# Edge writes of a graph network kernel: GpSimd waits once per unit of eight columns, and ScalarE compares a unit's first key column with the other seven

**Profile.** One profiled execution on the slowest core, in us unless ns is written; L12 is line 12 of the kernel. 1 busy time (PEld: TensorE's weight loads), 2 busy tenths in 40 slices (PEclk: granted clock), 3 DMA queues, 4 the chain that ended last, 5 costly groups with the idle time before them and its releaser, 6 DMA issues. The chain is left out here.

```text
span 2236.4 us, 31462 instructions
## 1 busy us (share of the span) xinstructions
PE 1822.9 (82%) x10221; PEld 1455.4 (65%) x10221; DVE 1340.6 (60%) x3792; ACT 716.1 (32%) x2453; POOL 1036.3 (46%) x913
## 2 busy tenths in 40 slices
PE   1566677688868999497575899999999999996997
PEld 1534365577767777387464667777677767884675
DVE  8777686998987777276335644445432246663444
ACT  0412354355555666261132321112222221112221
POOL 0355675788887777700556523333233334550000
PEclk9587777555668999795698899999999999997999
DMA  9999723422228999690675432222223213321000
GB/s 324 374 366 365 216 30 68 71 2 2 2 2 239 342 346 339 155 292 9 187 209 153 91 112 88 91 98 86 77 92 103 91 71 108 115 102 43 21 15 23
DMA packets 282947, 308.66 MB, mean 138 GB/s; under 512 B 89550, under 2 KB 243954, under 8 KB 282795
## 3 DMA queue, kind: packets, MB, share of 16 engines
q1 hardware_dynamic: 172506, 262.04, 34.9%
q0 software_dynamic: 65504, 14.80, 8.4%
q10 hardware_dynamic: 44784, 29.93, 4.4%
HBM read 179.35 MB, written 127.33 MB: 137 GB/s over the span
## 5 line engine op out<-in xcount | busy, mean ns | idle before, releaser
L517 POOL DMA_INDIRECT adj<-edgeF x391 | 630.4, 1612 | 319.0 <-issue 162.5
L2003 PE MATMUL bank<-hparts,count_ring 128*128 128x512 f32 x1875 | 535.5, 423 | 5.9 <-issue 3.5
L563 POOL CAST count_ring<-xT 128x640 fp32r<-128x640 f16 x375 | 277.5, 740 | 471.5 <-PE bank L2003 435.6
L2003 PEld LDWEIGHTS bank<-hparts,count_ring 128*128 128x128 f32 x1875 | 343.8, 190 | 92.3 <-issue 16.2
L1755 PE MATMUL bank<-rows,xT 128*128 128x256 f32 x1250 | 281.4, 387 | 50.5 <-DVE xT L1137 50.4
L1646 PE MATMUL key_banks<-ident,edgeF 128*128 128x128 f32 x832 | 180.8, 407 | 168.0 <-DVE accF L973 110.5
L1755 PEld LDWEIGHTS bank<-rows,xT 128*128 128x128 f32 x1250 | 240.3, 194 | 91.3 <-DVE xT L1137 55.3
L1646 PEld LDWEIGHTS key_banks<-ident,edgeF 128*128 128x128 f32 x832 | 170.0, 311 | 182.5 <-DVE accF L973 122.8
L973 DVE SCALAR_TENSOR_TENSOR accF<-key_banks,edgeF,oh 128x384 bf16<-128x384 f32 (+7 forms) x272 | 180.5, 725 | 40.9 <-ACT gF L698 24.2
L695 ACT ACTIVATE gF<-key_banks,edgeF 128x1024 bf16<-128x1024 f32 x96 | 101.6, 1109 | 278.5 <-PE bank L1665 205.4
L748 ACT ACTIVATE accF<-hT 128x128 f16<-128x128 f32 x325 | 98.3, 306 | 78.0 <-DMA hT<-adj 78.0
(11 more groups left out here) (437 smaller groups left out, 2989.9 us busy)
## 6 DMA issues: line engine op xcount, KB each, us to landing
adj<-hT SPq DMA_DIRECT2D x25, 3200.0 KB, 29.9
xT<-adj_c SPq DMA_DIRECT2D x75, 800.0 KB, 4.4
hT<-adj SPq DMA_DIRECT2D x65, 640.0 KB
vals<-adj SPq DMA_DIRECT2D x60, 640.0 KB, 9.7
adj_c<-accF ACTq DMA_DIRECT2D x125, 160.0 KB
xs_d<-oh SPq DMA_DIRECT2D x14, 512.0 KB, 4.1
xT<-in_L_ffn_W SPq DMA_DIRECT2D x112, 64.0 KB
accF<-xs_d ACTq DMA_DIRECT2D x56, 128.0 KB, 2.4
```

Of the source, the lines that this page charges most:

```text
L517: pool.indirect_dma_start(adj, bass.IndirectOffsetOnAxis(ap=idx[:, u:u + 1], axis=0), sums[:, u, :], None, compute_op=ALU.add).then_inc(se ...
L563: nc.gpsimd.tensor_copy(count_ring[:, a:b], counts[:, k % 2, a:b]).then_inc(sem("chunks"), 1)
L2003: last = mm(o, count_ring[:, d * P:(d + 1) * P], hparts[:, d, :], start=d == 0, stop=d == T - 1)
```

**Starting point.**

| what | value |
|---|---|
| median of three runs | 2235.89 us (2235.4 to 2238.44) |
| profiled execution, its own time | 2238.2 us |
| its span in the trace | 2236.4 us |
| PE busy | 1822.9 us (82%) |
| DVE busy | 1340.6 us (60%) |
| POOL busy | 1036.3 us (46%) |
| ACT busy | 716.1 us (32%) |
| indirect writes into `adj` (L517) | 391, first at 79.2 us, last at 949.7 us |
| first and last panel product (L1755) | 680.2 us, 1008.6 us |

**Reference program.**

```python
def _scatter_add(tgt, idx, src, axis=0):
    return tgt.at[idx].add(src)
...
edge_index = jnp.stack([src, dst])
xn = _layernorm(x, axis=-1)
# first layer, graph part (src, dst, edge_weight are its values, row and col)
h = x @ weight
msgs = values[:, None] * h[col]
out = jax.ops.segment_sum(msgs, row, num_segments=N_NODES)
```

**Change tried.** It has two parts. First, GpSimd's ring: there is one semaphore per column of a unit instead of three in turn. At the first column of a unit GpSimd waits for columns 0 to 5 of the unit before, at column 6 for column 6 of the unit before and at column 7 for column 7; at columns 1 to 5 it waits for nothing. SyncE's waits for a panel's writes go over the eight semaphores. Second, VectorE compares the first column of a unit only with itself (128 elements instead of 1024); ScalarE does the other seven blocks by a square and a Relu of 896 elements, in `square_first` and `find_first`, and leaves its row sums in `later1`, which VectorE adds in one more small instruction. VectorE's and TensorE's waits for `find_across` move from its end (`cross_ready`) to the end of its squares (`border_read`), where they only need the keys to be read, and VectorE's comparison also waits for `keys_read`, ScalarE's square of the first column. Three small VectorE instructions that divided counts by three fall away.

```diff
             def after_edges(u):
-                sp.wait_ge(sem(f"edges_added{u % 3}"), 16 * (u // 3 + 1))
+                sp.wait_ge(sem(f"edges_added{u % UB}"), 16 * (u // UB + 1))
...
                 for u in range(UB * n, min(UB * (n + 1), EC)):
-                    if u >= 3:
-                        pool.wait_ge(sem(f"edges_added{u % 3}"), 16 * (u // 3))
+                    b = u % UB
+                    if n >= 1:
+                        for c in range(UB - 2) if b == 0 else [b] if b >= UB - 2 else []:
+                            pool.wait_ge(sem(f"edges_added{c}"), 16 * n)
                     pool.indirect_dma_start(adj, bass.IndirectOffsetOnAxis(ap=idx[:, u:u + 1], axis=0),
-                                            sums[:, u, :], None, compute_op=ALU.add).then_inc(sem(f"edges_added{u % 3}"), 16)
+                                            sums[:, u, :], None, compute_op=ALU.add).then_inc(sem(f"edges_added{b}"), 16)
...
                     last = nc.scalar.activation(cross[:, i, b, :], key_banks[:, (n + 1) % 2, :], ACT.Square, bias=Kc[:, u:u + 1], scale=-1.0)
-                link(last)
+                last.then_inc(sem("border_read"), 1)
+                if n + 1 not in ASIDE:
+                    square_first(n + 1)
+                act.wait_ge(sem("border_read"), n + 1)
...
+            def square_first(n):
+                act.wait_ge(sem("keys_spread"), n + 1 + group_of(n))
+                if n >= 2:
+                    act.wait_ge(sem("sums_done"), n - 1)
+                nc.scalar.activation(same_at(n, 0, 1, UB), key_banks[:, n % 2, P:UB * P], ACT.Square, bias=Kc[:, n * UB:n * UB + 1],
+                                     scale=-1.0).then_inc(sem("keys_read"), 1)
+
+            def find_first(n):
+                act.wait_ge(sem("keys_read"), n + 1)
+                if n >= 2:
+                    act.wait_ge(sem("unit_ready"), n - 1)
+                nc.scalar.activation(same_at(n, 0, 1, UB), same_at(n, 0, 1, UB), ACT.Relu, bias=ones[:, 0:1], scale=-1.0,
+                                     accum_out=later1[:, n % 2:n % 2 + 1]).then_inc(sem("first_ready"), 1)
+
             def edge_units(first, end):
+                square_first(first)
+                find_first(first)
                 for n in range(first, min(end, UN - 1)):
                     find_across(n)
+                    if n + 1 < end:
+                        find_first(n + 1)
...
             def find_same(n):
                 dve.wait_ge(sem("keys_spread"), n + 1 + group_of(n))
+                dve.wait_ge(sem("keys_read"), n + 1)
                 if n >= 1:
-                    dve.wait_ge(sem("cross_ready"), n)
+                    dve.wait_ge(sem("border_read"), n)
                 for b in range(UB):
-                    u = n * UB + b
...
+                    u, end = n * UB + b, UB if b else 1
...
             def merge(n):
...
+                dve.wait_ge(sem("first_ready"), n + 1)
+                V.tensor_tensor(later[:, i, 0:1], later[:, i, 0:1], later1[:, i:i + 1], ALU.add)
...
             def merge_unit(n):
                 o = banks[2 + n % 2]
                 pe.wait_ge(sem("same_ready"), n + 1)
+                pe.wait_ge(sem("first_ready"), n + 1)
```

More of the change, by code:

```diff
@@ L177, in gps_kernel @@
         later, later2 = (wB[:, i:i + n].rearrange("p (s b) -> p s b", s=2) for i, n in ((1920, 2 * UB), (1936, 4)))
+        later1 = wB[:, 2042:2044]
         picked = wB[:, 1940:1940 + 2 * UB].rearrange("p (s n) -> p s n", s=2)
@@ L353, in panel_written @@
                 if k < T - 1:
-                    first, others = (sp.value_load(landed[0:1, i, k:k + 1], min_val=16, max_val=16 * ((EC + 2 - i) // 3)) for i in range(2))
+                    most_columns, last_column = (sp.value_load(landed[0:1, i, k:k + 1], min_val=16, max_val=16 * (UN - i)) for i in range(2))
                 else:
[L356 to L359, removed]
+                    most_columns, last_column = 16 * UN, 16 * (UN - 1)
+                for b in range(UB):
+                    sp.wait_ge(sem(f"edges_added{b}"), most_columns if b < UB - 1 else last_column)
             def load_pairs(k):
@@ L968, in find_same @@
                 dve.wait_ge(sem("keys_spread"), n + 1 + group_of(n))
+                dve.wait_ge(sem("keys_read"), n + 1)
                 if n >= 1:
-                    dve.wait_ge(sem("cross_ready"), n)
+                    dve.wait_ge(sem("border_read"), n)
                 for b in range(UB):
-                    u = n * UB + b
-                    last = V.scalar_tensor_tensor(same_at(n, b, b, UB), key_banks[:, n % 2, b * P:UB * P], Kc[:, u:u + 1],
-                                                  order[:, 0:(UB - b) * P], ALU.is_equal, ALU.mult, accum_out=later[:, n % 2, b:b + 1])
+                    u, end = n * UB + b, UB if b else 1
+                    last = V.scalar_tensor_tensor(same_at(n, b, b, end), key_banks[:, n % 2, b * P:end * P], Kc[:, u:u + 1],
+                                                  order[:, 0:(end - b) * P], ALU.is_equal, ALU.mult, accum_out=later[:, n % 2, b:b + 1])
                 last.then_inc(sem("same_ready"), 1)
@@ L1038, in _ @@
             link(V.tensor_scalar(most_i, most_i, 3, None, ALU.logical_shift_right))
-            link(V.scalar_tensor_tensor(most, most_i, 2.0, second, ALU.mult, ALU.add))
-            link(V.tensor_scalar(most_i, most, 2731.0, 700.0, ALU.mult, ALU.add))
-            link(V.tensor_scalar(most_i, most_i, 10, None, ALU.logical_shift_right))
-            V.tensor_copy(most, most_i).then_inc(sem("counted"), 1)
+            V.scalar_tensor_tensor(most, most_i, 2.0, second, ALU.mult, ALU.add).then_inc(sem("counted"), 1)
             dve.wait_ge(sem("turned_counts"), 2)
@@ L1047, in _ @@
             for i in range(2):
-                V.tensor_scalar(landed[0:1, i, :], need, float(16 * ((EC + 2 - i) // 3)), None, ALU.min)
+                V.tensor_scalar(landed[0:1, i, :], need, float(16 * (UN - i)), None, ALU.min)
             link(V.tensor_copy(fewest, banks[1][0:1, 64:64 + T - 1]))
@@ L1641, in spread_keys @@
                     pe.wait_ge(sem("same_ready"), n - 1)
+                    pe.wait_ge(sem("keys_read"), n - 1)
                 if n >= 3:
-                    pe.wait_ge(sem("cross_ready"), n - 2)
+                    pe.wait_ge(sem("border_read"), n - 2)
                 for b in range(UB):
```

**Outcome.** Faster: a run takes 0.89% less time than it did.

The changed kernel takes 2217.35 us (median of four runs, 2216.29 to 2218.7), the kernel before beside it 2237.16 us (2235.4 to 2239.17). The ratio is 0.9911, with a 95% interval from 0.9894 to 0.9929: 20 us faster, where the forecast said 2206 us and 30 us faster. The time lies inside the range that was given, 1 us above the upper end of the forecast's own case (2216). Of the two terms of the sum, the 24 us of GpSimd's run came, though not for the stated reason alone, and the 6 us from an earlier unit 14 did not.

A forecast was written before the change was run, and what follows sets the result against it. The prediction took GpSimd's edge writes, for which the panel products wait, to bound the kernel. 24 us from fewer waits plus 6 us from an earlier unit 14, off the 2235.89 us median, gave 2206 us; range 2192 to 2231.

The forecast's parts named there:

- the forecast's own case: Whole kernel: the main expectation, a time of 2198 to 2216 us, with a chance of 0.64.
- What bounds the kernel: End of the panel products: it hangs on GpSimd's edge writes, about 34 us beyond the panels' own pace.
- The ring's 24 us: GpSimd's edge writes: fewer waits save 19.3 us among panel loads and 4.7 us in other stretches.
- the waits fall to 3/8: GpSimd among panel loads: a wait stays as long but comes once in eight writes, not three; 30.9 us become 11.6.
- An earlier start of the products costs nothing of this: Panel products: the loads that slow GpSimd are as many as before, wherever they start; cost 0 us.
- The six us of unit 14: Start of GpSimd's unbroken run: unit 14 comes 6 us earlier through shorter VectorE comparisons; bounds 0 and 12 us.
- The 1 us charged for unit 10's late start: Units 10 to 13: VectorE's comparison starts 6.9 us later behind ScalarE's exponential, mostly lost already; 1 us net cost.
- The later part as a fixed length: Everything after the panel products end waits for them and was treated as unchanged in length.
- The stage of units 14 to 48: Units fall from 8.6 to 7.5 us each, 30 to 38 us over 35 units, off the path.
- its rival: Units 14 to 48: ScalarE becomes the bound, products start near 680, time 2206 to 2212 us; within the forecast's range.
- serial writes: GpSimd's writes are served one after another, so a deeper ring buys nothing: 2230 to 2236 us; chance 0.14.
- The slower rival: GpSimd's single wait per unit outgrows the many if landing rises to 8 us: 2251 us; chance 0.06.

The follow-up runs named there:

- experiment 2: Kernel before with only the comparisons changed (ScalarE compares most of each unit's first column), GpSimd's ring of three kept: 2238.47 us, ratio 1.0006.
- experiment 1: Kernel before with only GpSimd's ring of waits and semaphores changed, all comparisons left on VectorE: 2221.9 us, ratio 0.9931.
- 6: Changed kernel with a second wait per unit, the fifth write waiting for the unit's first two: 2236.78 us, ratio 0.9994 to the kernel before.
- experiment 5: Changed kernel with VectorE's packing of the first panel held back, so products start about as late as in the kernel before: 2220.02 us.
- 3: Changed kernel with the clearing zeros moved out of `hT` to another buffer, so ScalarE need not wait for the clearing: 2197.36 us.
- 4: Kernel before with the clearing zeros moved out of `hT` to another buffer and ScalarE's wait for the clearing dropped: 2228.52 us.
- experiment 8: Changed kernel with zeros moved, unit 10's first column ahead of the exponentials, and the third stage ending after unit 15 instead of 13: 2177.5 us.

**Why the prediction was right and wrong.**

**What bounds the kernel:** right. In every kernel the products end 71 to 73 us after panel 20's load, which hangs on GpSimd's writes, and two kernels whose products start 48 and 40 us earlier gain nothing (2) or little (the changed kernel against 1) by that.

**The ring's 24 us:** right in the sum, 24.1 us from unit 14 to panel 20's load, but in part by luck. The rule was that the waits fall to 3/8, since a wait keeps its price. That one write in three waits was read from four rows; in the whole stretch 36 of 83 did, neighbours among them. With the ring alone the run's waits fall from 37.6 to 21.3 us, that is to 0.57, and the run is 18.1 us shorter. In the full change they fall to 17.1, to 0.45, which saves 20.5 us; 3.3 us more come from single issues that took less long, which the forecast left alone and which scatter between 19.6 and 24.3 us in the kernels of the table. The rule nearly holds where products start early: 0.92, 1.05 and 1.05 us a wait at 2.7, two and one waits per unit (experiments 2 and 6, and the changed kernel). Under loads without a stop it doesn't: 1.10 us before, 1.62 and 1.51 for the single wait (experiments 1 and 5). So the sum rested on a cover that it didn't name, the early products with their long stops at the end. "An earlier start of the products costs nothing of this" holds; that it gives something to the new ring was not seen.

**The six us of unit 14:** wrong, and the step that failed. The gain of stages 0 to 9 was counted (3.4 + 2.6; the trace shows 9.5) and carried through to unit 14, without asking what ScalarE does between them. It waits there for a transfer that ends at the same time whatever the units do. The row was in the trace of before, on an engine that was read only where the change touches it. Unit 14 is 374.2 - (371.9 - 6) = 8.3 us later than forecast, of the 11 us by which the forecast was too low: 6 are the gain that the wait takes away, and in the other 2.3 lies unit 10's late start. Experiments 3 and 4 show it from the other side: take that wait away, and the change is worth 6.1 us at unit 14 and 31 us in all. The 1 us charged for unit 10's late start was not taken off, since 6 is the whole of 3.4 + 2.6, but it was right in size: from the first exponential's start to unit 13 it is 313.72 - 276.82 = 36.9 us before and 315.70 - 277.44 = 38.3 after, 1.4 more.

**The later part as a fixed length:** nearly. It lies between 1225.8 and 1231.7 us in the ten kernels, with no order in it by what was changed; in the profiled execution after it is 2.1 us longer than before, which is the rest of the gap between 21.6 us at the products' end and 19.5 in the spans.

**The stage of units 14 to 48:** from unit 14 ready to unit 48 ready it is 306.5 us before and 263.0 after, 43.5 shorter (30 to 38 were forecast), and in its even part, units 25 to 46, a unit takes 7.2 us (7.5 was forecast). So ScalarE does not bound the stage as its rival had it: between 480 and 600 us VectorE waits 2.1 us for it after the change and 8.9 before. The 2.0 us of work per unit that ScalarE took for 0.94 on VectorE did not lengthen the stage. The products start at 638.9 (645 was forecast); that this is off the path was right for the kernel before (experiment 2) and, likely, not quite for the new ring (experiment 5).

**The rivals:** serial writes would have left 2230 to 2236; experiment 1 excludes it, since the ring alone takes 15 us off. The slower rival's effect, dearer waits as they become fewer, exists under loads without a stop (1.62 for 1.10), but breaks even only at 2.7 times the price, one wait standing for 2.7. Its mechanism, a landing that grows to 8 us with the writes in flight, isn't seen: 5.5 us in the mean before, 5.9 with the ring alone and 5.7 after the change. A ring deeper than this one wasn't tried, since equal keys of neighbouring units would then be added by two DMAs in flight. The Trainium skill, "DMA: Bandwidth & Descriptors", section "Rules for kernel authors", says that an accumulating DMA reads its target and writes it later, so that another write to the same bytes in between is lost, and that one has to wait for the earlier one's semaphore; no run here shows it.

**What to carry to other kernels.**

An earlier result is worth nothing if the next step on its way waits for something that ends at a fixed time: follow the chain from the work that becomes faster to the work that sets the end, and read at each engine on the way what ended its idle time, not only on the engines that the change touches. A buffer that lends its space to a transfer (here zeros for clearing) ties its next writer to the end of that transfer; moving it was worth as much as the whole change in the changed kernel (20 us, and 8.8 in the kernel before). The waits for a landing cost less here the fewer they were, though not always in proportion, so one wait for a group in place of one per ring slot paid, and a wait that the bound engine has at a stage's border was filled by moving the border (experiment 8).

**What the runs showed that was not expected.**

A wait of GpSimd for a landing costs about the same at 2.7, two or one waits in eight writes (0.92, 1.05, 1.05 us) where the products start early and the loads come with stops at the end. Under loads without a stop, at 336 to 342 GB/s, it is 1.10 us at 2.7 waits, and 1.62 and 1.51 at one. The landing of a write of 1 KB takes hardly longer with at most eight writes in flight than with three: 5.9 and 5.7 us (ring alone, changed) for 5.5 in the mean, with single writes up to 7.0 in the ring of three. GpSimd's run over the same 273 writes, with nothing changed behind it, differed by up to 3.7 us between kernels, and the end of the clearing by 2.1 us between the six kernels that wait for it.
